# Attention scores of two quads as one unit, in two 64-row tiles of the array

### What is the reference?

```python
q = (x @ Wq.T + bq).reshape(B, S, N_HEADS, D_K)
k = (x @ Wk.T + bk).reshape(B, S, N_HEADS, D_K)
v = (x @ Wv.T + bv).reshape(B, S, N_HEADS, D_K)
scores = jnp.einsum('bqhd,bkhd->bhqk', q, k) * SCALE
scores = jnp.where(mask, scores, jnp.float32(-10000.0))
attn = jax.nn.softmax(scores, axis=-1) + jnp.float32(1e-09)
ctx = jnp.einsum('bhqk,bkhd->bqhd', attn, v).reshape(B, S, D_MODEL)
...
y = sum over top 6 of w_e * down_e(silu(gate_e(h)) * up_e(h)) + shared(h)
```

### What was edited?

TensorE now makes the scores of two quads in one call, in slots 0, 2, 4 and 6, and none in the odd slots. Both banks first get their mask product; then each of the three products is issued for the first 64 partitions (into `b_s[0]`) and for the last 64 (into `b_s[1]`), in turn. The number of matmuls stays; those of the products have 64 contraction rows in place of 128. A call waits for the exponentials of both quads of the call before it; before, quad q waited for those of quad q - 2. VectorE takes both maxima in the even slot. ScalarE's stream is as it was: exponentials of quad t in slot t.

```diff
@@ -728,8 +728,9 @@
                         dve.wait_ge(l_done, at(f, 1, 1))
                         dve.tensor_reduce(lmax[:], b_m[:, GT:GT + GS * E].rearrange("p (s e) -> p s e", s=GS),
                                           AX.X, ALU.max, negate=True).then_inc(l_max, 1)
-                    if a is not None and t < STEPS:
+                    if a is not None and t < STEPS and t % 2 == 0:
                         max_of(a, t)
+                        max_of(a, t + 1)
                     if e is not None and t == 7:
                         norm2(e)
                     if e is not None and t == 9:
@@ -859,19 +860,23 @@
                                     [x[:, kt, :] for x in zT], start=(kt == 0), stop=(kt == KT - 1))
                 return mm
 
-            def scores(a, q):
-                s, c = divmod(q, QUADS)
-                if q == 0:
+            def scores(a, o):
+
+                s, t = divmod(o, KT)
+                if o == 0:
                     pe.wait_ge(q_ready, at(a, KT, KT))
                     pe.wait_ge(kbd_ready, at(a, KBD, KBD))
-
-                if q >= 2:
-                    pe.wait_ge(exp_done, at(a, 4 * STEPS, 4 * (q - 1)))
-                pe.matmul(b_s[q % 2][:], ident_b[:], mask_b[:].unsqueeze(1).broadcast_to([P, 4, P]), start=True, stop=False)
-                t, heads = c // 2, slice(c % 2 * 4, c % 2 * 4 + 4)
-                m = passes(b_s[q % 2][:], [x[:, t, SEQ * s:SEQ * s + SEQ] for x in qT],
-                           [kbd[:, part, s, t, heads, :].rearrange("p j n -> p (j n)") for part in range(2)], start=False)
-                m.then_inc(s_done, 1)
+                for c in range(2):
+                    if o >= 1:
+                        pe.wait_ge(exp_done, at(a, 4 * STEPS, 4 * (2 * o - 1 + c)))
+                    pe.matmul(b_s[c][:], ident_b[:], mask_b[:].unsqueeze(1).broadcast_to([P, 4, P]), start=True, stop=False)
+                for i, (qp, kp) in enumerate(((0, 0), (0, 1), (1, 0))):
+                    for c in range(2):
+                        rows, heads = slice(P // 2 * c, P // 2 * c + P // 2), slice(4 * c, 4 * c + 4)
+                        m = pe.matmul(b_s[c][:], qT[qp][rows, t, SEQ * s:SEQ * s + SEQ],
+                                      kbd[rows, kp, s, t, heads, :].rearrange("p j n -> p (j n)"), start=False, stop=(i == 2))
+                        if i == 2:
+                            m.then_inc(s_done, 1)
 
             def pose_p(a, q):
                 pe.wait_ge(exp_done, at(a, 4 * STEPS, 4 * (q + 1)))
@@ -941,8 +946,8 @@
                         if later(e):
                             pe.wait_ge(exp_done, at(e - 1, 4 * STEPS, 4 * (STEPS - 1)))
                         pose(z, b_s[0]).then_inc(z_posed, 1)
-                    if a is not None and t < STEPS:
-                        scores(a, t)
+                    if a is not None and t < STEPS and t % 2 == 0:
+                        scores(a, t // 2)
                     if f is not None and t == 0:
 
                         pe.wait_ge(r_ready, at(f, 1, 1))
```

### What did one profiled run look like?

How to read it: one execution, slowest core, us unless ns; L and a number is a source line. 1 busy time by engine, 2 the same in 40 slices (tenths; PEclk the granted TensorE clock), 3 DMA queues, 4 the chain that set the end, 5 groups by cost and what they waited for, 6 DMA issues and landing times.

```text
span 3342.6 us, 79374 instructions
## 1 busy us (share of the span) xinstructions
PE 3011.4 (90%) x25346; PEld 2639.6 (79%) x25346; DVE 2562.7 (77%) x5949; ACT 1792.1 (54%) x6982; POOL 1448.6 (43%) x1938
## 2 busy tenths in 40 slices
PE   0008999999999999999999999999999999999998
PEld 0006888888888888888888888888888888888887
DVE  8986777777777777777777777777777777777774
ACT  1005565556555555555556555555555555555653
POOL 3002454444444444444445444544444444444533
PEclk9998999999999999999999999999999999999999
DMA  8641111111111111111111110111111111110110
GB/s 299 241 153 26 22 22 27 24 23 21 27 24 24 21 27 24 23 22 27 24 22 22 27 24 21 24 27 24 24 21 27 24 23 22 25 26 20 24 21 10
DMA packets 115652, 130.11 MB, mean 39 GB/s; under 512 B 13404, under 2 KB 103660, under 8 KB 115204
## 3 DMA queue, kind: packets, MB, share of 16 engines
q1 hardware_dynamic: 99488, 101.84, 13.3%
q0 software_dynamic: 6144, 16.79, 1.7%
q10 hardware_dynamic: 9572, 5.91, 0.7%
HBM read 74.15 MB, written 16.78 MB: 27 GB/s over the span
## 4 chain that ended last, share of the span: by engine, by line
PE 89%; issue 1%; ACT 1%; DVE 1%; POOL 0%; SPq 0%; DMA 0%; POOLq 0%; DVEq 0%
PE b_g L851 11%; PE b_g L853 9%; PE b_g L852 9%; PE b_pt L884 7%; PE b_s L852 5%; PE b_s L851 5%; PE b_s L853 5%; PE b_y L851 5%; PE b_y L852 5%; PE b_y L853 4%; PE b_ct L900 4%; PE b_s L870 4%; PE b_m L1020 3%; PE b_m L851 2%; PE b_ct L1001 1%
## 5 line engine op out<-in xcount | busy, mean ns | idle before, releaser
L449 ACT ACTIVATE early<-b_s,nm 128x128 f32<-128x128 f32 x2048 | 725.6, 367 | 358.1 <-DVE nm L641 348.0
L371 POOL TENSOR_TENSOR hh_lo<-late,hh_hi 128x256 fp32r<-128x256 f32 x640 | 473.4, 740 | 716.0 <-ACT hh_hi L462 709.6
L851 PE MATMUL b_g<-z2T_hi,gu_w_hi 128*128 128x256 f32 x2560 | 773.9, 302 | 0.0
L853 PE MATMUL b_g<-z2T_hi,gu_w_lo 128*128 128x256 f32 x2560 | 718.1, 281 | 0.0
L852 PE MATMUL b_g<-z2T_lo,gu_w_hi 128*128 128x256 f32 x2560 | 716.0, 280 | 0.0
L367 POOL TENSOR_TENSOR late<-late 128x256 f32<-128x256 f32 x512 | 392.0, 766 | 653.6 <-ACT late L529 332.5
L685 DVE SCALAR_TENSOR_TENSOR late<-late,b_g 128x256 f32<-128x256 f32 x640 | 268.5, 420 | 411.6 <-ACT late L537 409.6
L851 PEld LDWEIGHTS b_g<-z2T_hi,gu_w_hi 128*128 128x128 f32 x2560 | 486.2, 190 | 75.6 <-issue 58.4
L852 PEld LDWEIGHTS b_g<-z2T_lo,gu_w_hi 128*128 128x128 f32 x2560 | 486.1, 190 | 0.0
L853 PEld LDWEIGHTS b_g<-z2T_hi,gu_w_lo 128*128 128x128 f32 x2560 | 484.4, 189 | 0.0
L449 ACT ACTIVATION_READ_ACCUMULATOR early<-b_s,nm 128x1 f32 x2048 | 416.2, 203 | 0.0
(11 more groups left out here) (152 smaller groups left out, 7188.2 us busy)
## 6 DMA issues: line engine op xcount, KB each, us to landing
early<-in_table SPq DMA_DIRECT2D x58, 866.5 KB, 4.2
kbd<-early SPq DMA_DIRECT2D x512, 64.0 KB, 2.5
out<-late SPq DMA_DIRECT2D x64, 256.0 KB, 2.1
late<-in_table,gi POOLq DMA_INDIRECT x128, 2.8
late<-in_down ACTq DMA_DIRECT2D x1, 1024.0 KB
late<-in_gate ACTq DMA_DIRECT2D x2, 512.0 KB
late<-in_up ACTq DMA_DIRECT2D x2, 512.0 KB
late<-in_wq ACTq DMA_DIRECT2D x1, 256.0 KB
```

Source lines behind the costliest of these rows:

```text
L371: pool.tensor_tensor(hh[1][:, u % HBUF, :], hw[:, u % 2, :], hh[0][:, u % HBUF, :].bitcast(F32), ALU.subtract).then_inc(h_lo, 1)
L449: act.activation(pr[:, q % PRS, j, :], b_s[q % 2][:, SEQ * j:SEQ * j + SEQ], ACT.Exp, bias=nm[:, q, j:j + 1], accum_out=sm[:, s, hd:hd + 1 ...
L851: pe.matmul(dst, lhs[0], rhs[0], start=start, stop=False, **kw)
L853: return pe.matmul(dst, lhs[1], rhs[0], start=False, stop=stop, **kw)
```

### How fast was the old version?

| | before |
|---|---|
| median of 3 runs | 3346.31 us (3342.5 to 3347.03) |
| the profiled execution, its own time | 3344.4 us |
| its span in the trace | 3342.6 us |
| TensorE matmuls busy | 3011.4 us, 90% |
| VectorE busy | 2562.7 us, 77% |
| ScalarE busy | 1792.1 us, 54% |
| GpSimd busy | 1448.6 us, 43% |
| share of TensorE in the chain that ended last | 89% |
| granted TensorE clock, mean | 0.992 of full speed |

### What was predicted before the run?

TensorE was taken to bound the kernel (90% busy, 89% of the chain of waits). Saving 2.6 us less a stall of 1.5 gave 1.1 us per group, 70 us over 64 groups: 3276 us, range 3205 to 3365.

### Did it help?

Run time went up by 1.2%.

| | before | after |
|---|---|---|
| median | 3345.36 us | 3384.76 us |
| profiled execution, its own time | 3344.4 us | 3383.35 us |
| span in the trace | 3342.6 us | 3381.5 us |

The change made the kernel slower by 1.2%: ratio 1.0119, 95% interval 1.0101 to 1.0136. The page of the kernel after: busy time, and the chain that ended last by engine.

A forecast was written before the change was run, and what follows sets the result against it.

The forecast's parts named there:

- its less likely side: Slower, chance 0.19: row tiles don't run at once, a unit keeps 1.86 us, the stall stays; 90 us more, 3436 us.
- The wait: Slot 6: the unit stalls 1.5 us per group for quad 5's exponentials, behind ScalarE's copy of the transposed z2.
- the two tiles run at once: TensorE's score units: six products pair up in different row tiles, so a unit costs five turns of 0.23 us, 1.16 us.
- the saving: TensorE's four units per group: 1.16 us instead of 1.86 each, 2.8 us, about 2.6 after changing the tiling.
- changing the tiling: TensorE, each unit: an allowance of 0.05 us for changing the tiling.
- 64 equal groups: Whole kernel: the net gain of 1.1 us per group was taken over 64 groups, 70 us.

### Why was the prediction wrong?

The prediction was 70 us faster, with slower as its less likely side; the kernel became 39 us slower.

**The main cause of the outcome**: pairing makes TensorE wait, once per group, for the exponentials of quad 5. Both score banks must be empty before the unit of slot 6 (a unit is the eight matmuls that make the scores of two quads), and on ScalarE these exponentials stand behind the copy of z2 (the normalised input of the feed-forward part), which waits for TensorE's transposes of z2. The unit's second mask product starts 1.52 us after its first, where 0.23 is usual. With ScalarE taking the exponentials before the copy, in 1.43 us that it had spent idle, the same kernel took 3303.07 us: 82 us less than with the change alone, and 1.2% faster than before it. The same exchange without the pairing made the kernel slower, 3393.73 us. So this wait turned into a loss what is a gain without it.

**The wait was forecast, and its size nearly held.** The prediction read from ScalarE's and TensorE's timelines of slot 5 that the unit of slot 6 would stall 1.5 us; it waits 1.3 us longer than a unit that finds its banks free.

**That the two tiles run at once was right.** It was argued from column tiles alone. In the trace the two products of a pair (one for each half of the rows) start 3 ns apart, and with the same pairing but every product over all 128 rows the kernel took 3452.11 us, 67 us more than with the change.

**The step that failed is the saving.** The prediction set 0.65 us for a unit (five turns of 0.23 us in place of eight, less 0.05 for changing the tiling) and took it four times, 2.6 us per group; less the stall of 1.5 that left a gain of 1.1. With the exponentials of quad 5 taken first, so that the wait is gone, a group is 0.93 us shorter than before the change (47.13 to 46.20), a third of 2.6, and the wait of 1.3 us was more than that. Three things ate most of the rest:

- Changing the tiling costs far more than 0.05 us. A unit takes 1.43 us, not 1.21. The first pair follows the second mask product by 0.31 us and the second pair follows 0.34 us later; together that is 0.19 more than the 0.46 us from a mask product to the second product behind it before the change. The next full-width transposes follow the last pair by 0.32 us, 0.09 more than the usual 0.23. The weights of the first pair no longer load during the mask product. The Trainium skill, TensorEngine Tiling (Array Packing), Tiling Modes, says that a change of the tiling mode drains TensorE. The trace agrees in that either change costs time, 0.19 us on the way in and 0.09 on the way out. Four units save 4 x 0.43 = 1.7 us of TensorE, not 2.6.
- In slots 4 and 5 nothing of it reaches the end: 6.75 us before, 6.70 after, and 6.71 with all products over 128 rows. After the change TensorE's transposes of z2 wait there for VectorE. z2 is ready 3.42 to 3.44 us after its statistics in the kernel before, after, and in all five experiments, and before the change TensorE began the transposes only 0.15 us behind it, so there was next to nothing to gain. VectorE's second maximum is not what holds z2: with that maximum moved behind the normalisation, z2 came no earlier, and the kernel took 3407.83 us. In the traces the first half of the normalisation ends 0.16 us after a sum on GpSimd, whether it starts 0.12 or 0.54 us after that sum did.
- In slots 2 and 3 the two maxima come ahead of the work that the output projection waits for, and only 0.20 us of 0.43 is left. In one group the last of that work ends on VectorE at 2037.86 us, and the projection starts at 2037.92, 0.17 us after the last transpose ahead of it started; before the change that was 0.03, and VectorE's work had ended about 1 us ahead of the projection.

**The first groups were not thought of.** The sum went by 64 equal groups. The first two have few feed-forward units or none to put between the scores. There, as the traces read, TensorE, VectorE and ScalarE take turns on two banks, and the two groups take 87 us in place of 73. With these two alone taken quad by quad, the kernel took 3369.82 us, 15 us less than with the change.

Against the changed kernel, taking quad 5's exponentials first saved 82 us, taking the first two groups quad by quad saved 15, and giving up the tiles cost 67. These leave some 10 us of the 39 us open; that they add up was not tried. Slots 8 to 12 of a group are 0.12 us longer than before, 7 us over 62 groups, from the transposes that open slot 8; what makes them later was not tried.

### What carries over to other kernels?

When two buffers that took turns are filled together, the producer's next turn waits for the last reader of both. So look for what the readers' queues put ahead of that last read: here one copy, which waited for the producer, cost more than the tiles saved, and moving it behind the read turned +1.2% into -1.2%. Count a saving only in the stretches where the faster engine ends the wait, and look at the first iterations by themselves, where nothing fills the gaps. Row tiles next to full-width matmuls pay an edge at every change, so put as many products as possible between two edges.

### What did the runs show of the hardware?

- Two fp32r matmuls of 64 rows by 512 columns, in the two row halves and into two banks, run at once: they start 3 ns apart, and after the first pair a pair takes 0.235 us, as one matmul over all 128 rows does.
- Going from full-width matmuls to 64-row tiles costs about 0.19 us until the second pair starts, and going back 0.09 us; the weight load of the first tile comes 0.38 us after the load ahead of it ended.
- VectorE's first normalising instruction (128x256, f32) took 1.31 us when it started 0.12 us after a sum on GpSimd (128x512), and 0.89 us when it started 0.54 us after it: it ended 0.16 us after the sum in each kernel.
- With the longer waits of the first two groups the granted clock was lower too: over these groups 0.80 of full speed after the change and 0.89 before. As the clock is either 2.4 or 1.2 GHz, that is about 35 us of the 87 at the lower level after the change (2 x 0.20 x 87), and 16 us of the 73 before (2 x 0.11 x 73). TensorE had been idle for 5.09 us ahead of group 0's scores and for 3.42 us ahead of group 1's, and the clock went to the lower level within 2 us of either start; but before the change TensorE was idle there for 5.89 and 3.42 us, so these two are not what differs. What share of the 14 us is the clock's was not separated. The Trainium skill, TensorE: Matmul & The Clock Gate, Part 1: The HAM clock gate, says that the clock is set by how busy the engine has been of late; the rows agree as far as they go.
